# Spline pairs laced into the count rounds only, and message sums spread over all weight layers

**Profile.** How to read it: one execution, slowest core, us unless ns; L and a number is a source line. 1 busy time by engine, 2 the same in 40 slices (tenths; PEclk the granted TensorE clock), 3 DMA queues, 4 the chain that set the end, 5 groups by cost and what they waited for, 6 DMA issues and landing times.

```text
span 4614.3 us, 68099 instructions
## 1 busy us (share of the span) xinstructions
PE 2903.8 (63%) x16201; PEld 2067.8 (45%) x16202; DVE 2891.6 (63%) x6087; ACT 864.1 (19%) x1415; POOL 2649.7 (57%) x2557
## 2 busy tenths in 40 slices
PE   2444178365888888886889666679637777433333
PEld 2223068355666666662434333356535555332332
DVE  7999977765766666665677555532424444566666
ACT  0000000000111111116788322200103333100000
POOL 1377777877713477763555454500057776277776
PEclk9556555676999999998899787766558787555555
DMA  4000003000222333369889997978127777433333
GB/s 167 2 4 4 3 3 48 2 2 9 64 71 75 97 115 112 112 108 221 221 216 230 229 237 184 240 179 210 30 49 252 234 249 239 131 93 89 89 93 83
DMA packets 242082, 553.45 MB, mean 120 GB/s; under 512 B 100176, under 2 KB 145619, under 8 KB 217853
## 3 DMA queue, kind: packets, MB, share of 16 engines
q1 hardware_dynamic: 112016, 419.65, 31.7%
q0 software_dynamic: 87696, 89.40, 9.7%
q10 hardware_dynamic: 42192, 42.22, 4.1%
HBM read 313.77 MB, written 237.25 MB: 119 GB/s over the span
## 4 chain that ended last, share of the span: by engine, by line
PE 14%; POOL 14%; DMA 12%; issue 6%; DVE 5%; ACT 2%; ACTq 1%; SPq 0%; DVEq 0%; POOLq 0%
POOL arena L631 10%; DMA arena<-rows_h 5%; PE PS L800 3%; PE PS L879 3%; POOL basis L616 3%; DMA tab_z<-arena 3%; PE PS L936 2%; DMA hT<-adj 2%; PE PS L779 1%; DVE arena L1747 1%; ACT arena L1008 1%; ACT arena L1050 1%; DMA wide<-adj 1%; PE PS L828 1%; ACTq L1015 1%
## 5 line engine op out<-in xcount | busy, mean ns | idle before, releaser
L592 POOL DMA_INDIRECT msgs<-arena,crow x456 | 460.7, 1010 | 464.4 <-DVE arena L1491 371.0
L741 PE MATMUL PS<-arena 128*125 x4032 | 655.0, 307 | 65.7 <-issue 26.7
L616 POOL DMA_INDIRECT basis<-tab_t,row x416 | 401.2, 964 | 498.1 <-DMA tab_t<-t 371.6
L604 POOL DMA_INDIRECT arena<-tab_h,cdst x456 | 434.3, 952 | 356.8 <-DVEq L1150 154.4
L741 PEld LDWEIGHTS PS<-arena 128*125 x4032 | 512.2, 137 | 199.1 <-issue 193.0
L631 POOL DMA_INDIRECT arena<-tab_z,row x416 | 467.8, 1125 | 222.7 <-issue 126.4
L570 POOL DMA_INDIRECT rows_dram<-acc,early x392 | 441.3, 1126 | 200.3 <-issue 123.4
L579 POOL DMA_INDIRECT rows_cell<-wide,early x392 | 423.3, 1080 | 123.5 <-issue 123.5
L895 PE MATMUL PS<-wb 128*125 128x32 f32 x832 | 195.7, 398 | 409.5 <-DVEq L1700 409.5
L1448 DVE TENSOR_SCALAR arena<-iota_k,pay,basis 128x126 f16 x1512 | 394.6, 336 | 0.2 <-issue 0.2
L1443 DVE TENSOR_SCALAR arena<-iota,dstg 128x626 f16 x504 | 205.3, 407 | 296.1 <-PE PS L741 168.8
(11 more groups left out here) (275 smaller groups left out, 5141.5 us busy)
## 6 DMA issues: line engine op xcount, KB each, us to landing
tab_z<-arena SPq DMA_DIRECT2D x100, 1120.0 KB
arena<-adjw SPq DMA_DIRECT2D x37, 1367.2 KB
hT<-adj SPq DMA_DIRECT2D x56, 683.6 KB
wide<-adj SPq DMA_DIRECT2D x54, 683.6 KB
adjw<-acc SPq DMA_DIRECT2D x125, 273.4 KB
wide<-adjw SPq DMA_DIRECT2D x19, 1367.2 KB
hT<-adjw SPq DMA_DIRECT2D x19, 1367.2 KB
adj<-acc SPq DMA_DIRECT2D x125, 136.7 KB
```

Source lines behind the costliest of these rows:

```text
L592: nc.gpsimd.indirect_dma_start(out=msgs, out_offset=bass.IndirectOffsetOnAxis(ap=crow[:, 2 * b + u:2 * b + u + 1], axis=0), in_=xmsg[:, b ...
L604: nc.gpsimd.indirect_dma_start(out=hrow[:, n % GS, t, :], out_offset=None, in_=tab_h, in_offset=bass.IndirectOffsetOnAxis(ap=cdst[:, g:g + ...
L616: nc.gpsimd.indirect_dma_start(out=trow[:, g, :], out_offset=None, in_=tab_t, in_offset=bass.IndirectOffsetOnAxis(ap=row2[:, g:g + 1], axi ...
L741: mm = pe.matmul(PS[0:NP, at:at + HW], asrc[:, bass.ds(slot * (4 * LW) + l * LW, NP)], ahot[:, bass.ds(slot * (2 * HW) + n * HW, HW)], sta ...
```

**Old kernel.**

| | us |
|---|---|
| median of 3 runs | 4600.3 |
| lowest, highest | 4598.77, 4606.58 |
| profiled execution | 4616.06 |
| its span | 4614.3 |
| PE busy | 2903.8 (63%) |
| DVE busy | 2891.6 (63%) |
| POOL busy | 2649.7 (57%) |
| ACT busy | 864.1 (19%) |

**Computes.**

```python
x = x + _L0_gnn_ref(edge_index, h)   # one segment_sum over the edges
x = x + _L1_gnn_ref(...)             # ITERS = 4: nbr = segment_sum(x[src], dst); x = relu(alpha1*nbr + bias)
x = x + _L2_gnn_ref(...)             # 3 layers of gated graph convolution
#   agg = segment_sum(nw[:, None] * (x @ W)[src], dst); sigmoid and tanh gates
x = x + _L3_gnn_ref(...)             # spline convolution:
#   h = elu(spline_conv(ones, ..., stn1)); h = elu(spline_conv(h, ..., stn2))
#   t = (elu(h @ stn3)) @ stn4; new_pseudo = clip(pseudo + t[col] - t[row], 0, 1)
#   out = spline_conv(x, ..., basis of new_pseudo, conv_w)
#   spline_conv: per edge, 8 weighted products x[col] @ W[k_s], summed by segment over row
```

**Modification.** Before, `LACE` puts 24 pairs on 25 blocks in the count rounds (120 pairs) and 54 on 25 in the first two layers (108 pairs), and all 104 message sums on the third layer. After, all 228 pairs go with the 125 count blocks, and the sums with the 75 blocks of the three layers. Since the sums then occupy banks 4 to 7 in every layer, a layer's 25 gate products, which used five banks, use banks 0 to 3 and then bank 0 a second time, behind VectorE's read of it. ScalarE's reload of messages is cut into three parts in the same way.

```diff
-    upto = [min(min(i, COUNTS) * 24 // 25 + max(i - COUNTS, 0) * 54 // 25, NPAIR) for i in range((ROUNDS + LAYERS) * NJ + 1)]
+    upto = [min(i, COUNTS) * NPAIR // COUNTS for i in range((ROUNDS + LAYERS) * NJ + 1)]
     LACE = [range(a, b) for a, b in zip(upto, upto[1:])]
-    SUMS = [range(j * 2 * GTURNS // NJ, (j + 1) * 2 * GTURNS // NJ) for j in range(NJ)]
+    SPAN = LAYERS
+    SUMS = [range(j * 2 * GTURNS // (SPAN * NJ), (j + 1) * 2 * GTURNS // (SPAN * NJ)) for j in range(SPAN * NJ)]
+    SUM0 = (ROUNDS + LAYERS - SPAN) * NJ
+    FIRST = 20
...
-                    if k == ROUNDS + LAYERS - 1:
-                        for q in SUMS[j]:
+                    if i >= SUM0:
+                        for q in SUMS[i - SUM0]:
                             message_sums(q)
...
-                done = LACE[(ROUNDS + l + 1) * NJ - 1].stop
-                pe.wait_ge(x_read, done)
-                pe.wait_ge(x_copied, min(done + 1, NPAIR))
-                if l == LAYERS - 1:
-                    pe.wait_ge(sums_read, 1)
+                pe.wait_ge(x_copied, min(LACE[(ROUNDS + l + 1) * NJ - 1].stop + 1, NPAIR))
                 for j in range(NJ):
-                    c = BANK * (j // 5) + 3 * D * (j % 5)
+                    if j == FIRST:
+                        mm.then_inc(mm_done, 1)
+                        n_mm[0] += 1
+                        pe.wait_ge(mm_ready, n_mm[0])
+                    c = BANK * (j % FIRST // 5) + 3 * D * (j % 5)
                     mm = pe.matmul(PS[0:NP, c:c + 3 * D], acc[0:D, j:N:NJ], gate_w[:, l].rearrange("i g o -> i (g o)"),
...
-            def load_messages():
+            def load_messages(i0, i1):
-                for n in range(XS):
-                    act.wait_ge(x_sent[n], 32 * len(range(n, NPAIR, XS)))
-                for i in range(GTURNS):
+                if i0 == 0:
+                    for n in range(XS):
+                        act.wait_ge(x_sent[n], 32 * len(range(n, NPAIR, XS)))
+                for i in range(i0, i1):
                     if i >= 4:
                         act.wait_ge(gmsg_done, 2 + 2 * (i - 3))
                     act.dma_start(msum[:, i % 4], mview[:, U * i:U * i + U, :]).then_inc(m_loaded[i % 4], 16)
...
+                    if k >= LAYERS - SPAN:
+                        first = k - (LAYERS - SPAN)
+                        turns = [0] + [(SUMS[(n + 1) * NJ - 1].stop + 1) // 2 for n in range(SPAN)]
+                        load_messages(turns[first], turns[first + 1])
...
                 for a in range(0, NJ, 5):
-                    c = BANK * (a // 5)
+                    if a == FIRST:
+                        n_mm[0] += 1
+                        dve.wait_ge(mm_done, n_mm[0])
+                    c = BANK * (a % FIRST // 5)
                     got = PS[0:NP, c:c + 5 * 3 * D].rearrange("p (j d) -> p j d", d=3 * D)
                     TT(gates[:, a:a + 5, :], got, ...)
+                    if a == 0:
+                        signal(mm_ready)
```

More of the change, by code:

```diff
@@ L86, in gnn_kernel @@
     SHARE = N * 3 // 16 * 4
-    upto = [min(min(i, COUNTS) * 24 // 25 + max(i - COUNTS, 0) * 54 // 25, NPAIR) for i in range((ROUNDS + LAYERS) * NJ + 1)]
+    upto = [min(i, COUNTS) * NPAIR // COUNTS for i in range((ROUNDS + LAYERS) * NJ + 1)]
     LACE = [range(a, b) for a, b in zip(upto, upto[1:])]
-    assert upto[-1 - NJ] == NPAIR and E < 2 ** 16
-    SUMS = [range(j * 2 * GTURNS // NJ, (j + 1) * 2 * GTURNS // NJ) for j in range(NJ)]
+    SPAN = LAYERS
+    assert upto[-1 - SPAN * NJ] == NPAIR and E < 2 ** 16
+    SUMS = [range(j * 2 * GTURNS // (SPAN * NJ), (j + 1) * 2 * GTURNS // (SPAN * NJ)) for j in range(SPAN * NJ)]
+    SUM0 = (ROUNDS + LAYERS - SPAN) * NJ
+    FIRST = 20
     SPREAD = [min(50 + n * 4 // 3, NG - 1) for n in range(G2 // GT)]
@@ L1070, in copies_back @@
                             rows_back(b + 1)
-            def load_messages():
-                for n in range(XS):
-                    act.wait_ge(x_sent[n], 32 * len(range(n, NPAIR, XS)))
-                mview = msgs[0:P * G, :].rearrange("(p g) f -> p g f", p=P)
-                for i in range(GTURNS):
+            mview = msgs[0:P * G, :].rearrange("(p g) f -> p g f", p=P)
+            def load_messages(i0, i1):
[3 more added lines that the diff above has]
+                for i in range(i0, i1):
                     if i >= 4:
@@ L1117, in _ @@
                     copies_back(ROUNDS + k)
+                    if k >= LAYERS - SPAN:
+                        first = k - (LAYERS - SPAN)
+                        turns = [0] + [(SUMS[(n + 1) * NJ - 1].stop + 1) // 2 for n in range(SPAN)]
+                        load_messages(turns[first], turns[first + 1])
                     if k == LAYERS - 1:
-                        load_messages()
                         unary([(tmpB, tmpA, ACT.Exp)])
@@ L1521, in laced @@
                         messages(b)
-                    if k == ROUNDS + LAYERS - 1:
-                        for q in SUMS[j]:
+                    if k * NJ + j >= SUM0:
+                        for q in SUMS[k * NJ + j - SUM0]:
                             message_hots(q)
```

**Outcome.** Slower: a run takes 1.7% more time than it did.

The changed kernel takes 4678.11 us (median of 4 runs, 4662.56 to 4682.46) against 4599.53 us for the kernel before on the same chip: ratio 1.0173, 95% interval 1.0153 to 1.0194. It is slower by some 79 us. The forecast was 4573 us.

A forecast was written before the change was run, and what follows sets the result against it. GpSimd's scatters were to bound the count rounds (592 us, 109 more), while the three layers fell to 566 us (134 less). Less about a microsecond per layer, 25 us gained: 4573 us, range 4515 to 4625.

The forecast's parts named there:

- What bounds the count rounds: Count rounds after the change: GpSimd's scatters become the bound, one every 1.26 us, 2.53 us a pair.
- The count rounds held by transfers and ScalarE: Count rounds before the change: they end when transfers (about 231 GB/s) and ScalarE's 2.16 us casts are done.
- the size of the count rounds: Five count rounds: about 577 us of scatters plus turn losses and a slower first round, about 592 us, 109 more.
- Scatters: GpSimd in the count rounds: one scatter starts every 1.26 us, 228 pairs take about 577 us.
- Turns between rounds: Count rounds: six message buffers hold some 15 us of scatters, nearly hiding each turn; a few us lost at each.
- The layers: Three weight layers: 193 + 193 + 180 is 566 us, 134 less, the first two from 187 us at 235 GB/s.
- The gate products in four banks: Weight layers: the four-bank product costs about a microsecond per layer.
- The other side: Count rounds: ScalarE and TensorE, near 4.4 us a block, not overlapping GpSimd's queue; 130 us each, about 4635 us; slower 0.19.
- The sum: Whole kernel: count rounds 109 us more, layers 134 us less, about a microsecond per layer; balance 25 us gained, 4573 us.

**Why the prediction was wrong.**

**The main cause of the loss.** A pair costs little in a weight layer and much in a count round. The 108 moved pairs lengthened the five count rounds from 483 to 680 us, 1.8 us a pair. With the message sums put back on the last layer, so that only the pairs had moved, the first two layers fell from 220 and 218 to 182 us each: 74 us, 0.7 us a pair. That kernel took 4721 us, 2.8% over the kernel before. A weight layer waits for 1.56 MB a block, and beside that TensorE, ScalarE and GpSimd had room (TensorE was busy for 140 of 220 us with 54 pairs). A count block has no such room.

**What bounds the count rounds: right engine, incomplete.** The prediction said that GpSimd's scatters would become the bound. They did: GpSimd issues 456 of them in a chain of 649 us, and with one scatter per pair left out the rounds fell from 680 to 620 us and the time from 1.7% over the kernel before to 0.65% over it. But a second bound lies close beneath. With half the scatters a middle round still took 119 us, against 89 before the change and 130 with it, and GpSimd then stood idle for 68 us in one. Its blocks lasted 2.86 us with one pair and 4.1 to 4.6 with two, TensorE working with hardly a gap and ScalarE with little more. So of the 41 us that a middle round gained, halving the scatters takes back only about 11. The other 30 are held by the work for each pair on TensorE, ScalarE and VectorE as well. What shortening that work alone would bring was not run; by the trace, 91 scatters at 1.32 us and a turn of 8 to 11 us come to 130 us by themselves. The five rounds took 620 us even with half the scatters, more than the 592 us forecast with all of them, so the move loses even where GpSimd has room to spare.

**The count rounds held by transfers and ScalarE: half wrong.** The prediction had a count round end when the transfers and ScalarE's casts were done, from a DMA share of 0.92 at 231 GB/s. Before the change, ScalarE and VectorE waited for transferred counts for 3.3 us in the whole fourth round. A block with one pair lasted a steady 2.92 us, in which the rows of TensorE touch, and those of ScalarE too. These are consecutive rows of each in that round:

```profile
2430.18 1.70 PE L800 MATMUL PS<-arena,cur 125*32 125x448 f32 x14
2431.81 0.44 PE L767 MATMUL PS<-ident,arena 128*128 128x128 f32 x2
2432.09 1.03 PE L779 MATMUL PS<-iota,arena 128*128 128x256 f32 x4
2433.11 1.70 PE L800 MATMUL PS<-arena,cur 125*32 125x448 f32 x14
```

```profile
2430.87 2.19 ACT L1050 CAST arena<-hT 125x2340 f32<-125x2340 uint16 x1
2432.91 0.75 ACT L1021 COPY iota<-wb 128x256 f32 x2
2433.52 0.41 ACT L1037 COPY arena<-PS 128x256 f32<-128x256 f32 x1
2433.79 2.19 ACT L1050 CAST arena<-early 125x2340 f32<-125x2340 uint16 x1
```

ScalarE's part of the prediction was right. A further pair has to lengthen such a block on both engines, whatever the transfers do.

**The step that failed: the size of the count rounds, 592 us forecast and 680 measured.** The forecast was 577 us of scatters, nearly hidden turns and 15 us for what the turns still lose and a slower first round. Measured are 602 us of scatters, 47 us at the turns and 31 us at the two ends.

- Scatters: 1.32 us each and not 1.26, since 100 of the 456 last 1.08 to 1.43 us instead of 0.96.
- Turns between rounds: six message buffers were to hold 15 us of scatters and nearly hide a turn. At three of the four turns VectorE delivered no message for some 19.5 us, at the first for 27.5 us, and the buffers then held only 9 to 11 us, so GpSimd stood idle for 8 to 18 us each time. A buffer is not free when its scatter's span ends: where VectorE waited for one, it got it 2.8 to 9.8 us later. With eight buffers the four turns cost 26.5 us instead of 47, and the count rounds took 662 us.
- The ends: the first scatter comes 14 us into the first round, and the first layer starts 17 us after the last scatter (2767.7 to 2784.5 us), because the fold and the layer norm of the last round still follow.

**The layers: right mechanism, size off by 16 us.** Forecast 193, 193 and 180 us, measured 195, 206 and 181, so nearly all of the error is in the second; why that one is longer than the first stays open. Their DMA share is 0.88 to 0.92, as said, but as a mean over a layer they move 203 to 223 GB/s and not 235. Spreading the sums is the part of the change that pays: with them back on the last layer the three took 623 us, and that layer alone 258, with TensorE busy for 226. The gate products in four banks were to cost a microsecond a layer and cost none: in the first layer VectorE waited for them 9.75 and 0.68 us where it had waited 12.09 us for all at once.

**The other side.** The prediction's strongest case against itself was that ScalarE and TensorE, at 4.4 us a block, would not overlap with GpSimd's queue, for rounds of 130 us and 4635 us in all. The middle rounds then took 131, 130 and 130 us, but the agreement is partly luck: in such a round TensorE was busy for 109 us and GpSimd's scatters for 93 of 129, so they did overlap, and GpSimd's queue and its turn alone come to this length. The case left out that the first and the last round take 144 and 145 us, which is 30 us of the 43 by which it was too low. That ScalarE and TensorE lie close to GpSimd's pace, which it rests on, was right, and got too small a chance.

**The sum.** +197 and -118 make +79 us, where +109 and -134 were forecast. The timed difference is 79 us. The prediction's own terms give 4575 us, or 4578 with the gate products, and it said 4573; the 2 to 5 us play no part. With the pairs spread over the count rounds and the first layer the gain and the loss nearly cancel: count rounds 583 us, layers 608, against 483 and 700 before, and a ratio of 1.0017.

**What to carry to other kernels.**

Before work is moved between stages, price one unit of it in each stage by what its block waits for, not by the busy share of an engine: rows of the timeline that touch each other are a full engine, even where it is busy for two thirds of the whole kernel. Look for the stage that waits for transfers, since small work fits there (0.35 to 0.7 us a pair against 1.8 here). When a queue becomes the bound, look for the next bound beneath it, and add what the queue loses at every turn of the loop and at both ends. Count on buffers for less than their own length: here those for 15 us held 9 to 11 us when the turn came.

**What the runs showed of the hardware.**

GpSimd starts an indirect scatter of 128 rows of 256 bytes every 1.26 us at best (0.96 us and a gap of 0.30), and every 1.32 on average over 456, the turns left out. How long one lasts goes with what VectorE does meanwhile. In the kernel with one scatter per pair the median over the 228 is 1.16 us. The 113 of these that ran beside VectorE's cast of counts took 1.16 us, every one. The other 115 took 1.01 us on average, and only 2 of them 1.16 us. A scatter without the cast, and a cast with the scatter beside it:

```profile
2523.22 1.02 POOL L596 DMA_INDIRECT msgs<-arena,crow  x1 [1.16 <-DVE arena L1500]
2524.82 0.57 DVE L1516 CAST arena<-hT 125x785 f32<-125x785 uint16 x1
2525.06 1.16 POOL L596 DMA_INDIRECT msgs<-arena,crow  x1 [0.83 <-DVE arena L1500]
```

Idle time before it does not lengthen a scatter by itself: after 11.01 us of it one took 1.01 us. In the changed kernel the 139 scatters beside a cast took 1.09 us on average and the other 317 took 0.98. No run left the cast out, so that it is the cause is not shown.

TensorE's first count block of the fourth round in the changed kernel, behind 4.84 us of idle time, took 3.20 us at a granted clock of 0.50 (2510.5 to 2513.5 us). The next took 1.70 us at 1.00. These are the two levels of its clock, 1.2 and 2.4 GHz. The granted clock of the middle rounds as a whole is 0.91 to 0.92, and that of the layers 0.63 to 0.67.
